# Mixer: chunk states made with channels on the partitions, then turned for the carried product, which stands behind the fifth projection

**Profiler page.** How to read it: one execution, slowest core, us unless ns; L and a number is a source line. 1 busy time by engine, 2 the same in 40 slices (tenths; PEclk the granted TensorE clock), 3 DMA queues, 4 the chain that set the end, 5 groups by cost and what they waited for, 6 DMA issues and landing times. The chain is left out here.

```text
span 2618.7 us, 51215 instructions
## 1 busy us (share of the span) xinstructions
PE 2500.3 (95%) x18661; PEld 1592.8 (61%) x18722; DVE 2172.1 (83%) x4015; ACT 1808.8 (69%) x2864; POOL 1051.4 (40%) x1238
## 2 busy tenths in 40 slices
PE   7999999999999999999999999869999999999984
PEld 4555566566566556566566656557777677767742
DVE  7999788788889888888989978527888888878876
ACT  7887588587587687587677757415777677767763
POOL 1223233233232232333333323214667666666752
PEclk9999999999999999999999999989999999999998
DMA  6553344343343343253244234050000000000000
GB/s 191 183 170 135 129 141 134 121 144 102 123 141 114 130 149 130 89 177 134 100 180 151 87 120 137 17 225 14 18 23 25 22 22 21 14 30 22 18 13 17
DMA packets 98970, 255.84 MB, mean 98 GB/s; under 512 B 10400, under 2 KB 40224, under 8 KB 89376
## 3 DMA queue, kind: packets, MB, share of 16 engines
q1 hardware_dynamic: 98720, 252.54, 28.3%
HBM read 214.23 MB, written 38.27 MB: 96 GB/s over the span
## 5 line engine op out<-in xcount | busy, mean ns | idle before, releaser
L986 DVE SCALAR_TENSOR_TENSOR m_xbc<-m_raw,m_cw,m_xbc 128x512 f32<-128x512 f32 x960 | 810.4, 844 | 140.0 <-ACT m_xbc L755 118.7
L212 PE MATMUL m_pj<-m_xs,m_wp 128*128 128x512 f16 x1536 | 584.3, 380 | 0.6 <-ACT m_xbc L755 0.6
L214 PE MATMUL m_pj<-m_xs,m_wp 128*128 128x512 f16 x1536 | 583.6, 380 | 0.0
L213 PE MATMUL m_pj<-m_xs,m_wp 128*128 128x512 f16 x1536 | 583.4, 380 | 0.0
L415 POOL COPY m_tails<-m_raw 128x3 f32<-128x3 f32 x320 | 91.2, 285 | 752.3 <-ACT m_xbc L755 752.0
L754 ACT ACTIVATE m_raw<-m_pj 128x512 f32<-128x512 f32 x320 | 188.8, 590 | 193.0 <-PE m_pj L214 192.5
L214 PEld LDWEIGHTS m_pj<-m_xs,m_wp 128*128 128x128 f16 x1536 | 150.6, 98 | 182.3 <-issue 1.9
L212 PEld LDWEIGHTS m_pj<-m_xs,m_wp 128*128 128x128 f16 x1536 | 153.8, 100 | 160.6 <-issue 8.7
L760 ACT ACTIVATE m_xbc<-m_xbc 128x512 f32<-128x512 f32 x320 | 200.9, 628 | 72.8 <-DVE m_xbc L986 71.5
L755 ACT ACTIVATE m_xbc<-m_pj,m_cb,m_cw 128x512 f32<-128x512 f32 x320 | 246.7, 771 | 0.0
L213 PEld LDWEIGHTS m_pj<-m_xs,m_wp 128*128 128x128 f16 x1536 | 150.7, 98 | 152.9 <-issue 1.6
(11 more groups left out here) (245 smaller groups left out, 5861.8 us busy)
## 6 DMA issues: line engine op xcount, KB each, us to landing
m_wp<-parts SPq DMA_DIRECT2D x56, 1536.0 KB, 8.5
m_cumB<-cums SPq DMA_DIRECT2D x64, 512.0 KB, 3.8
m_ecB<-ecums SPq DMA_DIRECT2D x128, 128.0 KB, 3.1
parts<-m_wp SPq DMA_DIRECT2D x8, 1536.0 KB, 7.8
m_xin<-in_x SPq DMA_DIRECT2D x8, 1024.0 KB, 11.3
m_xr<-in_x SPq DMA_DIRECT2D x8, 1024.0 KB, 7.2
late<-in_w1T SPq DMA_DIRECT2D x16, 512.0 KB, 5.4
x<-m_xr SPq DMA_DIRECT2D x32, 256.0 KB, 2.0
```

What stands on the lines that cost most here:

```text
L212: eng.matmul(out, ahi(k), bhi(k), start=(k == 0), stop=False)
L213: eng.matmul(out, ahi(k), blo(k), start=False, stop=False)
L214: mm = eng.matmul(out, alo(k), bhi(k), start=False, stop=(k == n - 1))
L986: dve.scalar_tensor_tensor(out=acc, in0=raw[t % 2][:, k:k + T], scalar=cw[:, ch:ch + 1, k], in1=acc, op0=ALU.mult, op1=ALU.add).then_inc(S ...
```

**Timings so far.**

- time, median of 3 (lowest to highest): 2620.95 us (2619.61 to 2622.09)
- profiled execution: its time, its span: 2620.46 us, 2618.7 us
- mean granted TensorE clock: 0.982 of full speed
- TensorE matmul busy: 2500.3 us, 95%
- TensorE weight load busy (beside the matmuls): 1592.8 us, 61%
- VectorE busy: 2172.1 us, 83%
- ScalarE busy: 1808.8 us, 69%
- GpSimd busy: 1051.4 us, 40%

**Computes.**

```python
dt = softplus(dt_raw + dt_bias);  a = dt * A;  cum = cumsum(a)            # within a chunk
Y_intra = einsum('bchls,bcshp->bclhp', scores * decay * dt, Xc)
w = exp(cum[:, :, -1:, :] - cum) * dt
S = einsum('bcshg,bcshp->bchgp', Bc * w[..., None], Xc)                     # chunk state
dlast = exp(cum[:, :, -1, :])
carry -> dl * carry + s            # scan over chunks; Hprev is the carry ahead of each chunk
Y_inter = einsum('bclhg,bchgp->bclhp', Cc * exp(cum)[..., None], Hprev)    # carried product
y = Y_intra + Y_inter + D_skip * Xc
```

**Change tried.** The operands of the chunk-state product change places: the weighted x (128x64) is loaded as weights and B (128x128) moves, so that the states come out with the channels of the two heads on the partitions (0 to 63 and 64 to 127) and G along the row. VectorE's carry then takes both heads in one instruction, with a decay that differs by partition (`dl`, made by two activations instead of one), and writes a new tile `hs`. Four transposes turn `hs` into `tp[1]`, a new ScalarE instruction copies them to `hc`, and the carried product reads `hc` as before. The carried product moves from ahead of the fifth projection to behind it.

```diff
+        hs = sb("hs", [P, NC, P])
...
-        both = {n: sb(n, [P, 2, H * NC]) for n in ("dt", "ncum", "w", "dl")}
+        both = {n: sb(n, [P, 2, H * NC]) for n in ("dt", "ncum", "w")}
+        dl = sb("dl", [P, 2, PAIRS * NC])
...
             def state(it):                                  # GpSimd
-                after(pool, "yi_full", it)
-                after(pool, "h", it * 8)
+                after(pool, "hT", it)
+                after(pool, "h", it * 4)
...             # memset or copy of hst, now to hs[:, 0, :]
...
                 pe.wait_ge(S["silu"], it * TILES + 2)       # TensorE
-                after(pe, "h", it * 8)
+                after(pe, "h_turned", it)
                 turn(1, tp[1], "b0T")
...
                 for c in range(NC):
                     for h in range(2):
-                        mm = pe.matmul(tp[1][:, c * P + h * HD:c * P + (h + 1) * HD], bn[:, h, c * P:(c + 1) * P],
-                                       xw[:, c * P + h * HD:c * P + (h + 1) * HD], start=True, stop=True)
+                        mm = pe.matmul(tp[1][h * HD:(h + 1) * HD, c * P:(c + 1) * P], xw[:, c * P + h * HD:c * P + (h + 1) * HD],
+                                       bn[:, h, c * P:(c + 1) * P], start=True, stop=True)
                 mm.then_inc(S["s_full"], 1)
...
                 mm.then_inc(S["y_full"], 1)
-                pe.wait_ge(S["h"], it * 8 + 6)
-                pe.wait_ge(S["hc0"], it + 1)
+                pe.wait_ge(S["h"], it * 4 + 4)
+                for c in range(NC):
+                    tr = pe.transpose(tp[1][:, c * P:(c + 1) * P], hs[:, c, :], ident[:, :])
+                tr.then_inc(S["hT"], 1)
+                if more:
+                    project(it + 1, 4)
+                pe.wait_ge(S["h_turned"], it + 1)
                 for c in range(NC):
                     for h in range(2):
                         mm = pe.matmul(psI[h * HD:(h + 1) * HD, c * P:(c + 1) * P], hc[:, c, h * HD:(h + 1) * HD], feat(3 + h, c),
...
-                if more:
-                    project(it + 1, 4)
                 if j == 7 and next_too:
                     sums(blk + 1)
...
+            def state_turned(it):                           # ScalarE
+                act.wait_ge(S["hT"], it + 1)
+                after(act, "yi_full", it)
+                act.activation(hc[:, :, :].rearrange("p c d -> p (c d)"), tp[1][:, :], ACT.Copy).then_inc(S["h_turned"], 1)
...
                     silu(n, 1)
                     evac(n, 3)
+                state_turned(it)
...             # evac(n, 4) moves ahead of x_high(blk + 1, ...)
...
             def state(it, c):                               # VectorE
                 if c == 0:
                     dve.wait_ge(S["s_full"], it + 1)
                     dve.wait_ge(S["hc0"], it + 1)
-                    after(dve, "yi_full", it)
-                for h in range(2):
-                    if c:
-                        dve.wait_ge(S["h"], it * 8 + 2 * c + h - 1)
-                    dst = hc[:, c + 1, h * HD:(h + 1) * HD] if c < NC - 1 else hst[:, it % PAIRS, h * HD:(h + 1) * HD]
-                    dve.scalar_tensor_tensor(out=dst, in0=hc[:, c, h * HD:(h + 1) * HD], scalar=column("dl", it, h, c),
-                                             in1=tp[1][:, c * P + h * HD:c * P + (h + 1) * HD], op0=ALU.mult, op1=ALU.add).then_inc(S["h"], 1)
+                    after(dve, "hT", it)
+                else:
+                    dve.wait_ge(S["h"], it * 4 + c)
+                dst = hs[:, c + 1, :] if c < NC - 1 else hst[:, it % PAIRS, :]
+                at = it % PAIRS * NC + c
+                dve.scalar_tensor_tensor(out=dst, in0=hs[:, c, :], scalar=dl[:, it // PAIRS % 2, at:at + 1],
+                                         in1=tp[1][:, c * P:(c + 1) * P], op0=ALU.mult, op1=ALU.add).then_inc(S["h"], 1)
```

More of the change, by code:

```diff
@@ L146, in mixer @@
             "cum_out ecum_out cum_in ecum_in h_zero "
-            "pj_full evac head tail conv0 conv1 silu z_silu xT b0T b1T b_evac sc_full s_full y_full yi_full exp masked scaled g h hc0 yst ysum "
+            "pj_full evac head tail conv0 conv1 silu z_silu xT b0T b1T b_evac sc_full s_full y_full yi_full exp masked scaled g h hc0 hT h_turned yst ysum "
             "part_in0 part_in1 part_in2 part_act part_dve part_out0 part_out1 abs_full abs_read wstep ctx_in kv_in kv_full kput vput kzero "
@@ L271, in pass_cum @@
                 sp.dma_start(cum_d[blk % 2], cumT[:, :]).then_inc(S["cum_out"], 16)
-                sp.wait_ge(S["tab_exp"], blk * 3 + 3)
+                sp.wait_ge(S["tab_exp"], blk * 4 + 4)
                 sp.dma_start(ecum_d[blk % 2], ecumT[:, :]).then_inc(S["ecum_out"], 16)
@@ L417, in state @@
             def state(it):
-                after(pool, "yi_full", it)
-                after(pool, "h", it * 8)
+                after(pool, "hT", it)
+                after(pool, "h", it * 4)
                 if it // PAIRS % NB == 0:
-                    pool.memset(hc[:, 0, :], 0.0).then_inc(S["hc0"], 1)
+                    pool.memset(hs[:, 0, :], 0.0).then_inc(S["hc0"], 1)
                 else:
-                    pool.tensor_copy(hc[:, 0, :], hst[:, it % PAIRS, :]).then_inc(S["hc0"], 1)
+                    pool.tensor_copy(hs[:, 0, :], hst[:, it % PAIRS, :]).then_inc(S["hc0"], 1)
             def select(it):
@@ L667, in _ @@
                     pe.wait_ge(S["tab_read"], blk * 2 + 2)
-                    pe.wait_ge(S["tab_exp"], blk * 3 + 3)
+                    pe.wait_ge(S["tab_exp"], blk * 4 + 4)
                 if j == 1 and blk:
@@ L823, in exp_sums @@
                 after(act, "w_set", blk)
-                for n, dst in enumerate((tabs["ws"][:, :], both["dl"][:, blk % 2, :])):
-                    act.activation(dst, sc[1][:, (n + 1) * H * NC:(n + 2) * H * NC], ACT.Exp).then_inc(S["tab_exp"], 1)
+                act.activation(tabs["ws"][:, :], sc[1][:, H * NC:2 * H * NC], ACT.Exp).then_inc(S["tab_exp"], 1)
+                for h in range(2):
+                    side = slice(h * HD, (h + 1) * HD)
+                    act.activation(dl[side, blk % 2, :].rearrange("p (j c) -> p j c", c=NC),
+                                   sc[1][side, 2 * H * NC:3 * H * NC].rearrange("p (j s c) -> p s j c", s=2, c=NC)[:, h], ACT.Exp).then_inc(S["tab_exp"], 1)
                 act.activation(ecumT[:, :], sc[1][0:H * NC, 256:256 + P], ACT.Exp).then_inc(S["tab_exp"], 1)
@@ L939, in _ @@
                     y_high(blk - 1, 2)
+                if more:
+                    evac(n, 4)
                 if j in (4, 5) and next_too:
@@ L942, in _ @@
                     x_high(blk + 1, 2 * (j - 4) + 1)
-                if more:
-                    evac(n, 4)
                 if j == PAIRS - 1 and next_too:
@@ L1073, in weigh_steps @@
             def weigh_steps(blk):
-                dve.wait_ge(S["tab_exp"], blk * 3 + 1)
+                dve.wait_ge(S["tab_exp"], blk * 4 + 1)
                 dve.tensor_tensor(both["w"][:, blk % 2, :], tabs["ws"][:, :], both["dt"][:, blk % 2, :], ALU.mult).then_inc(S["w_set"], 1)
```

**Effect.** New time over old: 1.0025, so close to no change.

The changed kernel is slower by a quarter of a per cent: 2628.09 us (median of 11 runs, 2626.16 to 2630.64) against 2621.26 us for the kernel before on the same chip, ratio 1.0025, 95% interval 1.0016 to 1.0035. The profiled execution took 2626.74 us, its span 2625.0 us, the mean granted TensorE clock 0.983 of full speed (0.982 before).

A forecast was written before the change was run, and what follows sets the result against it. TensorE was taken to bound the mixer. Per pair, about 0.8 us saved on chunk states and 0.44 us added by transposes were netted to 0.35 us, 22 us over 64 pairs; 2621 minus 21 gave 2600 us, range 2591 to 2613.

The forecast's parts named there:

- chunk states turned: TensorE's chunk-state product, per pair of heads: from 1.74 us to the 0.93 us form of the product within the chunk, saving about 0.8.
- carried product behind the fifth projection: TensorE's order, per pair of heads: the carried product only moves, with no time added or saved.
- four transposes: TensorE, per pair of heads: the four new transposes cost what four cost now, 0.44 us.
- TensorE bounds the mixer: Mixer, 330 to 1000 us: TensorE fills all 670.00 us, VectorE 573.83; changing TensorE's order moves the end unless another engine stalls it.
- the copy, its waits and VectorE are covered: ScalarE's copy, 0.6 us more per pair, and handovers hide behind the 2.6 us projection; VectorE gets shorter.
- a saving on TensorE is paid out in all 64 rounds: Whole mixer: net 0.35 us less per pair over 64 pairs, 22 us; blocks' ends may swallow a little.
- The named way to the other side: Chunk-state product: half-width products don't overlap and keep 1.74 us, transposes add 64 times 0.44 us, 2649 us; slower had chance 0.06.

**Why the prediction was wrong.**

The forecast was 2600 us, 21 us faster; the kernel became 6.8 us slower (2628.09 against 2621.26 us). The main cause: TensorE sets the round, and the change gave its order two more stretches of products with 64 columns of weights among those with 128, whose borders, the places where the width changes, the forecast priced at nothing. At such a border TensorE doesn't load the next weights while the product ahead still streams: the load starts together with its own matmul, after 0.42 us without a load behind a projection, and that matmul starts 0.31 us behind the last one ahead of it instead of 0.21. The carried product moved behind the fifth projection, with nothing else changed, made the kernel 13.6 us slower (2633.82 us); the full change with the two 64-column products side by side again took 2613.48 us, 6.75 us faster than before.

Point by point, per round of one pair of heads (22.37 us before), with the length of a steady round in the kernels that had only that part:

| part | forecast | measured | read from |
|---|---|---|---|
| chunk states turned | about -0.8 | -0.60 | 21.77 us with this part alone |
| carried product behind the fifth projection | 0 | +0.26 | 22.63 us with this part alone |
| four transposes | +0.44 | +0.48 | 22.51 us with, 22.03 us without them |
| sum | -0.35 | +0.14 | 22.51 us, the changed kernel |

The measured parts add up: 22.37 - 0.60 + 0.26 = 22.03, the kernel without transposes, and 0.48 more is 22.51. The 0.14 us of 63 rounds are 8.8 us, against 6.8 measured. The whole times add up less well: -24.5 us for the turned states, 13.6 for the move and 23 for the transposes make 12 us. The forecast's own sum is slightly off as well: from its rows the net is 0.37 us (0.81 less 0.44) and 24 us over 64 pairs, where it has 0.35 and 22; that changes nothing.

- That TensorE bounds the mixer: right. It was busy for all of the 670 us looked at, before and after, and the changed order shows in the time.
- That the turned product saves about 0.8 us: right in its mechanism, too large. Its price of 0.93 us was taken from the product within the chunk, with the carried product of the same width behind it, so that it held no border on that side. In its new place the product stands for 1.03 us and the scores ahead of it for 1.88 instead of 1.78: 0.10 us on each side.
- That the carried product "only moves": this is the step that failed most, a term put at nothing that measured 0.26 us a round. Before, the two 64-column products shared one way in and one way out. Apart, each has its own: a start 0.31 us behind the projection instead of 0.21, the first product 1.02 us instead of 0.93, the carried one 1.03 instead of 0.97. The trace of the kernel before showed it, in the weight loads: 0.42 us idle ahead of the first 64-column product, none listed ahead of the second. The forecast took no account of it.
- That four transposes cost 0.44 us: nearly right. They follow a 64-column product, so their first load comes late too: they stand for 0.50 us and cost 0.48 a round; behind a projection, in the kernel with the two 64-column products side by side again, they stand for 0.44.
- That the copy, its waits and VectorE are covered: right. With the transposes taken out and the copy and its waits left in, the kernel took 2603.9 us, 16.3 us less than the kernel before. In the changed kernel ScalarE still sits idle for 1.48 us before the evacuation behind the copy, and VectorE is busy for 559.35 of 670 us, where it was 573.83.
- That a saving on TensorE is paid out in all 64 rounds: too simple. The turned states alone save 0.60 us in a steady round, 38 us over 63, but the time fell by 24.5 us (2595.72 us). The first eight rounds gained 1.0 us where 4.8 were due, with VectorE busy for 175.84 of 190 us there (50 to 240 us), and TensorE's waits for VectorE's scaled x rose from 4.9 to 9.8 us in all. The forecast named the first block as the place where VectorE is close, and still counted the saving there. Why the seven long rounds of some 44 us, one per block, gained only 1.6 of 4.2 us stays open.
- The named way to the other side, half-width products into one bank that don't overlap and keep 1.74 us (2649 us), did not happen: they stand for 1.03 us.

The Trainium skill, on its page TensorEngine Tiling (Array Packing), section Key Properties, says "Changing tiling mode (not just tile) drains the TensorE". This case's traces agree as far as they show it: wherever the weights go from 128 to 64 columns or back, the load starts only with its own matmul, after 0.42 us without one behind a projection. Here a second stretch of 64-column products costs 0.26 us a round.

**To carry to other kernels.**

Read the price of a product with few weight columns together with its borders: from the last matmul ahead of it to the first one behind it, and look at the weight loads for idle time on both sides. On an engine that sets the round, put products of the same width side by side before looking for a better form of any of them; here the order alone was worth 14 us (from 6.8 us above the kernel before to 6.75 us below it), twice what separated the changed kernel from the one before. A part that moves without changing is still a term of the sum.

**What the runs showed of the hardware.**

- A change between weights of 128 and 64 columns, the latter with outputs that alternate between two halves of the partitions, cost TensorE about 0.1 us on entering (a start 0.31 us behind a projection's last matmul instead of 0.21, or scores of 1.88 us instead of 1.78) and up to 0.1 on leaving (1.02 us instead of 0.93) at a granted clock of 1.00; a stretch split in two cost 0.26 us a round.
- In float32, eight products of 128 partitions with 128 columns of weights and 64 moving columns stand for 1.74 us, hardly less than with 128 moving columns (1.78 us for the scores); with the operands exchanged, alternating between the two halves of the output partitions, the same work stands for 1.03 us, with the border behind it. The sixteen weight loads beside the matmuls are busy for 1.97 us with 128 columns (the scores) and for 0.85 us with 64 (the turned chunk states).
- Two semaphore waits in TensorE's order cost nothing that shows in the kernel with the products side by side again: the transposes' 128-column load behind a wait runs 0.21 us ahead of its matmul (363.00 and 363.21), and the product within the chunk stands for 0.92 us with a wait behind it.
